# FFN weights transposed by DMA and their scales spread through DRAM, in place of TensorE transposes and a TensorE broadcast

**Profiler page.** How to read it: one execution, slowest core, us unless ns; L and a number is a source line. 1 busy time by engine, 2 the same in 40 slices (tenths; PEclk the granted TensorE clock), 3 DMA queues, 4 the chain that set the end, 5 groups by cost and what they waited for, 6 DMA issues and landing times.

```text
span 293.0 us, 4581 instructions
## 1 busy us (share of the span) xinstructions
PE 282.8 (97%) x1256; PEld 206.1 (70%) x1256; DVE 246.0 (84%) x477; ACT 161.1 (55%) x280; POOL 181.1 (62%) x149
## 2 busy tenths in 40 slices
PE   5998999999999999999999999999999999999992
PEld 2685777777777777777777777777777777777761
DVE  3698799888898887989889888888889989888675
ACT  3658665645655564665556466455546645644331
POOL 1644457586666658566666856656685765666453
PEclk9999999999999999999999999999999999999998
DMA  7993253865849587595948867494865949445594
GB/s 209 418 424 97 45 171 107 281 206 187 228 152 290 157 279 205 180 240 153 312 127 258 220 197 239 123 318 150 267 194 195 254 119 320 154 115 188 138 290 185
DMA packets 44393, 61.47 MB, mean 210 GB/s; under 512 B 34912, under 2 KB 35168, under 8 KB 40416
## 3 DMA queue, kind: packets, MB, share of 16 engines
q1 hardware_dynamic: 44384, 61.36, 68.0%
HBM read 36.45 MB, written 16.78 MB: 182 GB/s over the span
## 4 chain that ended last, share of the span: by engine, by line
PE 94%; DMA 2%; DVE 1%; issue 1%; ACT 0%; SPq 0%; DVEq 0%
PE y_ps L256 20%; PE y_ps L257 20%; PE y_ps L258 20%; PE z_ps L301 18%; PE w_ps L238 5%; PE w_ps L239 5%; PE w_ps L240 5%; DMA w_base<-w_base_t_dram 2%; PE w_ps L376 1%; PE w_ps L327 0%; DVE z_last L633 0%; PE y_ps L317 0%; PE z_ps L312 0%; DVE w_lo L527 0%; DVE w_ps L523 0%
## 5 line engine op out<-in xcount | busy, mean ns | idle before, releaser
L662 POOL TENSOR_TENSOR xt_lo<-xt,xt_hi 128x512 fp32r<-128x512 f32 x64 | 82.7, 1293 | 94.6 <-ACT xt_hi L416 86.7
L256 PE MATMUL y_ps<-w_hi,xt_hi 128*128 128x512 f32 x256 | 100.5, 393 | 1.8 <-issue 1.4
L421 ACT ACTIVATE q<-y_ps,y_inv 128x512 f32<-128x512 f32 x64 | 44.1, 690 | 105.0 <-DVE y_inv L541 105.0
L257 PE MATMUL y_ps<-w_lo,xt_hi 128*128 128x512 f32 x256 | 99.7, 390 | 0.0
L258 PE MATMUL y_ps<-w_hi,xt_lo 128*128 128x512 f32 x256 | 99.6, 389 | 0.0
L671 POOL TENSOR_TENSOR out_sb<-z,x_res 128x512 f32<-128x512 f32 x62 | 80.2, 1295 | 8.4 <-DVE z L548 8.4
L533 DVE TENSOR_TENSOR y_ps<-y_ps,bias_all 128x512 f32<-128x512 f32 x64 | 44.5, 695 | 19.0 <-PE y_ps L258 19.0
L301 PE MATMUL z_ps<-f_q,q_t 128*128 128x512 bf16 x244 | 58.0, 380 | 0.0
L256 PEld LDWEIGHTS y_ps<-w_hi,xt_hi 128*128 128x128 f32 x256 | 48.1, 188 | 14.0 <-issue 3.4
L257 PEld LDWEIGHTS y_ps<-w_lo,xt_hi 128*128 128x128 f32 x256 | 48.2, 188 | 10.2
L258 PEld LDWEIGHTS y_ps<-w_hi,xt_lo 128*128 128x128 f32 x256 | 48.1, 188 | 10.2
(11 more groups left out here) (64 smaller groups left out, 138.8 us busy)
## 6 DMA issues: line engine op xcount, KB each, us to landing
x_res<-x_in_dram SPq DMA_DIRECT2D x16, 1024.0 KB, 6.6
xt<-x_t_dram SPq DMA_DIRECT2D x15, 1024.0 KB, 5.2
out_dram<-out_sb SPq DMA_DIRECT2D x30, 512.0 KB, 3.2
w_base<-w_base_t_dram SPq DMA_DIRECT2D x2, 512.0 KB, 6.4
xt<-x_t_dram SPq DMA_DIRECT2D x2, 512.0 KB, 7.7
f_raw<-ffn_w_dram SPq DMA_DIRECT2D x2, 512.0 KB, 9.7
q_t<-q_int SPq DMA_TRANSPOSE x62, 2.6
out_dram<-out_sb SPq DMA_DIRECT2D x3, 256.0 KB, 2.0
```

The lines of the kernel that those rows point to most:

```text
L256: nc.tensor.matmul(ps[:], hi, w_hi[:, s, k], start=(k == 0), stop=False)
L257: nc.tensor.matmul(ps[:], hi, w_lo[:, s, k], start=False, stop=False)
L421: nc.scalar.activation(q[:, t % 2], y_ps[t][:], ACT.Copy, bias=MAGIC + Q_OFF, scale=y_inv[:, n:n + 1]).then_inc(q_set, 1)
L662: nc.gpsimd.tensor_tensor(xt_lo[:, s, t], xt[:, s, t], xt_hi[:, s, t].bitcast(fp32), ALU.subtract).then_inc(xt_lo_set, 1)
```

**Old kernel.**

| what | us |
|---|---|
| median of 3 runs (lowest to highest) | 295.06 (294.87 to 295.9) |
| the profiled execution: its time; its span | 294.75; 293.0 |
| busy: TensorE, VectorE, ScalarE, GpSimd | 282.8, 246.0, 161.1, 181.1 |
| TensorE's share of the chain that ended last | 94% |
| ScalarE's copies out of the two banks: `f_q` (L447), `f_scale` (L450) | 1.04, 0.59 |
| VectorE's copy to `f_q` (L600); GpSimd's `f_diag` (L686) | 0.68; 1.04 |
| last low half of the second batch's weights, L527, on VectorE | 26.90 to 27.59 |
| low half of the third batch's gated LoRA matrix, L657, on GpSimd | 27.69 to 28.97 |

**Reference program.**

```python
def cond(x, w, W_base, b_base, As, Bs):
    out = einsum('btc,oc->bto', x, W_base) + b_base
    h = einsum('btc,erc->bter', x, As)
    return out + einsum('bter,eor,be->bto', h, Bs, w) * 2.0

def ffn(lhs, rhs):                       # scale: max(absmax, 1e-12) / 127
    lhs_scale, rhs_scale = absmax_scale(lhs, (2,)), absmax_scale(rhs, (0,))
    q_lhs = clip(round(lhs / lhs_scale), -127, 127).astype(int8)
    q_rhs = clip(round(rhs / rhs_scale), -127, 127).astype(int8)
    return dot(q_lhs, q_rhs, int32).astype(float32) * lhs_scale * rhs_scale

return x + ffn(cond(x, cond_8, W_base, b_base, As, Bs), rhs)
```

**Modification.** ScalarE writes the quantized FFN weights a second time, as plain bf16 integers (`f_int`), and SyncE transposes them by DMA, one 128-column block `n` at a time, straight into `f_q`. The scales `f_step` are stored to a DRAM buffer and loaded back broadcast to all partitions. `ffn_weights`, the copies out of its banks and `f_diag` go, as does the wait of tile 4's product. The new DMAs stand in SyncE's order behind the transposes of tiles 0 and 1.

```diff
@@ SyncE
+            def transpose_ffn(n):
+                sp.wait_ge(f_int_set, n + 1)
+                sp.dma_start_transpose(f_q[:, :, n * P:(n + 1) * P], f_int[:, n]).then_inc(f_q_in[n], 16)
+            def spread_ffn_scales():
+                sp.wait_ge(f_step_out, 16)
+                sp.dma_start(f_scale[:], f_step_dram.unsqueeze(0).to_broadcast([P, N])).then_inc(f_scale_in, 16)
...
                             transpose_q(j - 1, (t - 1) % NT)
+                        if first and n == 1:
+                            sp.wait_ge(f_step_set, 1)
+                            sp.dma_start(f_step_dram.rearrange("(n p) -> p n", n=NB), f_step[:],
+                                         allow_slow_non_contiguous=True).then_inc(f_step_out, 16)
+                            transpose_ffn(0)
+                            transpose_ffn(1)
+                        if first and n == 2:
+                            spread_ffn_scales()
+                            transpose_ffn(2)
+                            transpose_ffn(3)
@@ TensorE
-                if isinstance(j, int) and j == NT:
-                    pe.wait_ge(f_scale_set, 1)
...
-            def ffn_weights():
-                pe.wait_ge(ident_bf_set, 1)
-                for n in range(NB):
-                    pe.wait_ge(f_round_set, n + 1)
-                    for k in range(KO):
-                        to = z_ps[k // 2][:].bitcast(bf16)[:, (k % 2) * N + n * P:(k % 2) * N + (n + 1) * P]
-                        tr = nc.tensor.transpose(to, halves(f_round[:, n])[:, k * P:(k + 1) * P], ident_bf[:])
-                tr.then_inc(f_transposed, 1)
-                pe.wait_ge(f_diag_set, 1)
-                pe.wait_ge(q_set, 1)
-                nc.tensor.matmul(y_ps[0][:], ones[:], f_diag[:].rearrange("p n c -> p (n c)"),
-                                 start=True, stop=True).then_inc(f_spread, 1)
...
                         if first and n == LAG:
-                            pe.wait_ge(f_q_set, 2)
+                            for f in f_q_in:
+                                pe.wait_ge(f, 16)
@@ ScalarE
                     nc.scalar.activation(f_round[:, n], f_raw[:, n], ACT.Copy, bias=MAGIC + Q_OFF,
                                          scale=f_inv[:, n:n + 1]).then_inc(f_round_set, 1)
-            def take_ffn_weights():
-                act.wait_ge(f_transposed, 1)
-                nc.scalar.activation(f_q[:, 0:2].rearrange("p k n -> p (k n)"), z_ps[0][:].bitcast(i16),
-                                     ACT.Copy, bias=-Q_OFF).then_inc(f_q_set, 1)
-                act.wait_ge(f_spread, 1)
-                nc.scalar.copy(f_scale[:], y_ps[0][:]).then_inc(f_scale_set, 1)
+                for n in range(2 * h, 2 * h + 2):
+                    act.wait_ge(f_round_set, n + 1)
+                    nc.scalar.activation(f_int[:, n], f_round[:, n], ACT.Copy, bias=-(MAGIC + Q_OFF)
+                                         ).then_inc(f_int_set, 1)
@@ VectorE
                 if isinstance(j, int) and j == 0:
-                    dve.wait_ge(f_scale_set, 1)
+                    dve.wait_ge(f_scale_in, 16)
...
-                dve.wait_ge(f_transposed, 1)
-                nc.vector.tensor_scalar_add(f_q[:, 2:4].rearrange("p k n -> p (k n)"),
-                                            z_ps[1][:].bitcast(i16), -Q_OFF).then_inc(f_q_set, 1)
@@ GpSimd
-            pool.wait_ge(f_step_set, 1)
-            nc.gpsimd.tensor_tensor(f_diag[:], ident[:].unsqueeze(1).to_broadcast([P, NB, P]),
-                                    f_step[:].unsqueeze(2).to_broadcast([P, NB, P]), ALU.mult).then_inc(f_diag_set, 1)
```

More of the change, by code:

```diff
@@ L65, in adaln_ffn_kernel @@
         f_round = sb("f_round", [P, NB, O])
-        f_diag = sb("f_diag", [P, NB, P])
+        f_int = sb("f_int", [P, NB, O], bf16)
+        f_step_dram = nc.dram_tensor("f_step_dram", (N,), fp32, kind="Internal").ap()
         f_scale = sb("f_scale", [P, N])
@@ L109, in adaln_ffn_kernel @@
             sem(n) for n in ("f_max_set", "f_step_set", "f_inv_set", "f_round_set"))
-        f_transposed, f_q_set = sem("f_transposed"), sem("f_q_set")
-        f_diag_set, f_spread, f_scale_set = sem("f_diag_set"), sem("f_spread"), sem("f_scale_set")
+        f_int_set, f_q_in = sem("f_int_set"), [sem(f"f_q_in{n}") for n in range(NB)]
+        f_step_out, f_scale_in = sem("f_step_out"), sem("f_scale_in")
         a_gated_set, a_hi_set, a_lo_set = sem("a_gated_set"), sem("a_hi_set"), sem("a_lo_set")
@@ L290, in last_transposes @@
                 pe.wait_ge(q_set, TILES - 1 + n)
+                if n == 0:
+                    pe.wait_ge(ident_bf_set, 1)
                 to = y_ps[n][:].bitcast(bf16)
@@ L351, in pair @@
                         n = NT * s + t
-                        if first and n == NT:
-                            ffn_weights()
                         if first and 2 <= n <= NT:
@@ L479, in first_batch @@
                 weights_hi(NT + 3, 1, 3)
-                take_ffn_weights()
                 tokens_hi(0, 1, 2)
```

**Estimate beforehand.** TensorE was taken to bound the steady part. With the 3.44 us gain used up, late FFN transposes (1.5 us) and VectorE (0.5 us) were to add 2 us, giving 297.0 us, range 295.0 to 298.7.

**Outcome.** Change in run time: +2.8%.

The kernel became slower: 303.94 us median of 6 runs (303.14 to 305.48), against 294.97 us (294.36 to 295.9) for the kernel before on the same chip, a ratio of 1.0279, 95% interval 1.0251 to 1.0306 (the two medians alone give 1.0304). The profiled execution took 303.14 us, with a span of 301.4 us, 8.4 us more than the 293.0 us before.

The account below looks back on a forecast made before the run.

Parts of the forecast that it names:

- TensorE's delay at the first integer product reaches the end whole: TensorE, busy for all 42.90 us of the steady stretch: whatever delays or frees it around 25 us reaches the end nearly whole.
- The 3.44 us of transposes, broadcast and wait that leave TensorE are gone again behind ScalarE's conversions: Second batch's first product: four ScalarE conversions, 2.5 us, delay its last weights; it ends near 31 us as before, losing 3.44 us.
- Each FFN transpose lands 2.4 to 2.8 us after its issue, the last near 33.4 us: SyncE's four transposes ahead of the first integer product: each holds the queue 1.19 us; the product starts 1.5 us late.
- VectorE, late behind ScalarE, costs 0.5 us more: Second integer bank: VectorE, shifted by over 2 us behind ScalarE, frees it late, costing some 0.5 us more.

**Why the prediction was wrong.**

It forecast 297.0 us (295.0 to 298.7) and slower; it is slower, at 303.94 us, far outside the range. The direction was right, and not by the miss: with the store's landing mended (16-byte pieces, below) the kernel was still 1.4% slower than before. One step carried most of the miss, and a smaller term was wrong too. TensorE waits for the FFN weights ahead of its first product with them, the first integer product; the steps are judged around it.

**TensorE's delay at the first integer product reaches the end whole: right.** The fold behind the product began 8.4 us later than before, and the span grew by 8.4 us. Of these, 2.0 us were there before the edited stretch: the first quantization began 1.97 us later than in the profile before, and "less the start" below means less such a difference.

**The 3.44 us of transposes, broadcast and wait that leave TensorE are gone again behind ScalarE's conversions: right.** The fifth tile's product lost 0.82 and 1.11 us waiting for weight halves that came behind the four conversions on ScalarE (1.14 us for each two, so 2.3 us where 2.5 us were forecast). It was to end near 31 us, as before; less the start, it ended at 30.7 us (the fold behind it began at 32.62 us).

**Each FFN transpose lands 2.4 to 2.8 us after its issue, the last near 33.4 us: wrong, and this is the step that failed.** They took 5.0 to 8.2 us, and the last two were issued at 32.5 and 33.7 us (30.5 and 31.8 us less the start), not near 29.6 and 30.8 us. So the product was 5.1 us late, less the start, and not 1.5 us. The prediction priced them by the token transposes alone, took the store of the scales as off the path, and gave it no landing time at all.

The main cause of the loss is that store: 512 scales written to DRAM in pieces of 4 bytes. It landed 10.1 us after its issue; SyncE waited for it before it spread the scales to all partitions and issued the last two transposes, and DMAs issued after it didn't land before it did. Three runs show it. With the scales left on TensorE and the transposes kept, these landed in 2.4 to 4.1 us and the kernel took 297.1 us. With the weights left on TensorE and only the scales sent through DRAM, the store took 12.3 us, and a token transpose that landed after 3.1 us before took 7.2 us. With only the store rearranged into 128 pieces of 16 bytes, it landed after 4.2 us, the transposes in 2.4 to 3.8 us, and the kernel took 299.59 us (297.39 us in its profiled execution). Its first integer product was 1.39 us late, less the start: what the prediction had asked for (1.5 us) when the DMAs were as fast as it took them to be. In the profiles, less the start, 5.0 of the change's 6.4 us are thus the store's (6.4 less 1.4); by the timed runs it is half to two thirds of the loss (half by the ratios, 1.0279 to 1.0137; 5.7 of 9.0 us by the medians, each less the kernel before timed beside it), and that kernel's runs spread over 4.3 us.

Moving only the wait was not enough: with the spread behind the transposes the kernel took 301.54 us, as the transposes still took 3.7 to 8.3 us. Nor was another queue: with the store issued by GpSimd they took 5.1 to 9.4 us and the kernel 301.06 us. The Trainium skill, "DMA: Bandwidth & Descriptors", section "Issuing engines are not separate DMA queues", says that DMAs started by different engines run on the same 16 DMA engines and interleave there; the trace agrees in that a store on either engine holds SyncE's transposes and lands late, 11.0 us for GpSimd's and 10.1 us for SyncE's. The same page, section "Rules for kernel authors", says that a strided last dimension becomes one descriptor per element; the trace agrees for SyncE's store: the change's profile has 384 packets more than that with 128 pieces of 16 bytes, so 512 for the 512 scales.

**VectorE, late behind ScalarE, costs 0.5 us more: wrong.** No wait of TensorE for VectorE's rescaling shows there. In its place stood a term that the prediction didn't have: the granted clock fell to its lower level, to a mean of 0.53 between 31 and 42 us, after TensorE had waited twice and while it waited for the FFN weights, and the first two integer products took 2.86 us in place of 1.55 us. With idle matmuls filling the waits the clock stayed at 1.00 and they took 1.54 us, so this term is 1.3 us. The 5.1, 1.3 and 2.0 us make up the 8.4 us of the profile.

What stays open: why a store whose packets are through by about 24.6 us lands only at 32 us, and which part of the DMA hardware holds the others' landing meanwhile. No run shows either why the last two transposes, issued after the store had landed at 32.1 us, still took 5.7 and 5.0 us, with the DMA engines idle from 32 to 34 us; that they landed in 3.8 and 3.0 us with the 16-byte pieces ties this to the store and no more. Also open is whether the change has a part in the slower start, and what the remaining 1.4% of the kernel with 16-byte pieces is made of in its slower, unprofiled runs, with mean clocks of 0.979 to 0.990 where the three fastest have 0.995 and 0.996.

**What to carry to other kernels.**

A small transfer isn't a cheap one: count its pieces, look for a measured landing of that shape before it is put ahead of anything that is waited for, and keep the last dimension of a store to DRAM contiguous. Where a new DMA goes into a busy stretch, price the DMAs behind it too, as their landing may be tied to it. And work taken off the bounding engine is worth only what the engines that now come last leave over: here ScalarE's conversions had used up all but some 0.5 us of the gain of 3.44 us before any DMA was late.

**What was not expected of the hardware.**

A 2 KB store in 4-byte pieces took 10.1 to 12.3 us to land in the five profiles that hold it, on either queue and in 512 packets or 16, and 4.2 us in 16-byte pieces. DMAs issued a few microseconds after the 4-byte store, transposes within SBUF that don't touch its data, landed at nearly the same moment as it: in the kernel with the weights on TensorE, at 32.2 us beside the store's 32.0 us.

TensorE's start differs between the profiles. The first matrix products (start, length), before in the first line, the change in the second, from the two timelines:

```profile
6.52 1.10 PE L327 MATMUL w_ps<-w_base,ident 128*128 128x512 f32 x2 [1.61 <-DMA w_base<-w_base_t_dram]
```

```profile
6.44 2.05 PE L331 MATMUL w_ps<-w_base,ident 128*128 128x512 f32 x2 [1.33 <-DMA w_base<-w_base_t_dram]
```

No instruction of that stretch was edited, and the same products ran at half the rate, until 10.9 us, after the same eight warm-up matmuls; the granted clock in the records is 1.00 there in both profiles. All profiles but two show it, with a first quantization 1.2 to 2.2 us late. The two are those of the kernel before and of the one with the weights on TensorE, just the kernels that transpose no weights by DMA, so these profiles do not rule out that the change brings it about. Times speak for a start that varies from run to run of one kernel. On one chip 19 runs of the kernel before fall into 294.4 to 294.9 us (6) and 296.0 to 296.8 us (13), with none between; on another chip one of 12 lies between, at 295.5 us. The kernel with the scales on TensorE has six runs at 296.7 to 297.1 us and four at 298.3 to 298.6 us, and the profiled one, with the slow start, is of the four. But no kernel has a profile of both groups, so that the start makes them is not shown. If it does, 1.2 to 2.2 us of a difference between two single executions of this kernel can be its start.
